# Layer 1 attention: TensorE's order of keys, score units and weighing written out step by step

**Profiler page.** The page is one execution under the profiler, slowest core; times in us unless marked ns, Lnnn a source line. Parts: engine busy times, 40 slices in busy tenths (PEclk is TensorE's granted clock), DMA queues, the critical chain, the costliest instruction groups (busy, mean ns, idle before and its releaser), DMA issues. The chain is left out here.

```text
span 1725.6 us, 27244 instructions
## 1 busy us (share of the span) xinstructions
PE 1626.4 (94%) x8810; PEld 1219.4 (71%) x8810; DVE 1080.4 (63%) x2489; ACT 847.3 (49%) x1592; POOL 714.2 (41%) x741
## 2 busy tenths in 40 slices
PE   6899998999988999999999999899989999999998
PEld 5688887888767667767667767587745555568887
DVE  3656568999738677777677777345766776410222
ACT  3465565443326555555555555443245565653321
POOL 1212223444647566666566665376101111222221
PEclk9999999999999999999999999999989999999999
DMA  8522333220200000000000000373522422231111
GB/s 249 183 90 62 97 90 82 62 66 23 78 15 7 20 19 32 19 19 26 19 19 32 19 19 19 112 234 101 167 48 54 88 64 58 52 102 55 49 49 49
DMA packets 113020, 114.16 MB, mean 66 GB/s; under 512 B 39776, under 2 KB 72000, under 8 KB 112896
## 3 DMA queue, kind: packets, MB, share of 16 engines
q1 hardware_dynamic: 110592, 108.40, 22.3%
q10 hardware_dynamic: 2304, 4.20, 0.7%
HBM read 83.97 MB, written 28.44 MB: 65 GB/s over the span
## 5 line engine op out<-in xcount | busy, mean ns | idle before, releaser
L1474 ACT ACTIVATE a_p<-a_sm,a_nmax 128x640 f32<-128x640 f32 (+7 forms) x256 | 198.6, 777 | 141.0 <-DVE a_nmax L1435 139.4
L1517 POOL TENSOR_SCALAR a_p<-a_p,a_rinv 128x640 f32<-128x640 f32 (+7 forms) x256 | 190.6, 748 | 164.3 <-DVE a_rinv L1443 163.2
L1435 DVE CUSTOM_DVE_ANT_0 a_sm<-ps,maskb 128x640 f32<-128x640 f32 (+7 forms) x256 | 192.1, 751 | 97.0 <-PE ps L1379 95.1
L2371 DVE CUSTOM_DVE_ANT_0 ga_sm<-ps,strip 128x640 f32<-128x640 f32 (+1 forms) x224 | 163.2, 755 | 72.5 <-PE ps L2278 71.0
L2392 ACT ACTIVATE ga_pt<-ps 128x1024 f32<-128x1024 f32 (+1 forms) x192 | 147.8, 810 | 113.6 <-PE ps L2301 112.6
L1391 PE MATMUL ps<-ident,a_p 128*128 128x128 f32 x1152 | 172.5, 275 | 17.0 <-DVE a_pt L1450 16.8
L1391 PEld LDWEIGHTS ps<-ident,a_p 128*128 128x128 f32 x1152 | 135.4, 140 | 42.6 <-issue 16.9
L2432 POOL TENSOR_SCALAR_AFFINE_SELECT ga_pt<-ga_pt 128x512 f32<-128x512 f32 x64 | 40.6, 635 | 266.1 <-ACT ga_pt L2392 266.0
L1379 PE MATMUL ps<-kh,lq_qh 128*128 128x512 f32 (+4 forms) x384 | 128.6, 389 | 16.5 <-DVE a_nmax L1435 11.0
L952 DVE SCALAR_TENSOR_TENSOR idx<-ix_r,ix_sgc,idx 128x256 f32<-128x256 f32 (+6 forms) x105 | 90.8, 885 | 73.9 <-ACT ix_r L918 73.9
L1406 PE MATMUL ps<-a_pt,vst 128*64 128x512 f32 (+3 forms) x768 | 134.2, 492 | 1.8 <-DVE a_pt L1450 1.1
(11 more groups left out here) (315 smaller groups left out, 3976.6 us busy)
## 6 DMA issues: line engine op xcount, KB each, us to landing
idx<-ctx_d SPq DMA_DIRECT2D x32, 256.0 KB, 3.3
idx<-wvo_d SPq DMA_DIRECT2D x32, 256.0 KB, 4.0
ga_qst<-qkd SPq DMA_DIRECT2D x42, 128.0 KB, 4.3
f_wr<-in_L_ffn_w SPq DMA_DIRECT2D x18, 256.0 KB, 2.7
x<-in_L_attn_hidden_states SPq DMA_DIRECT2D x16, 256.0 KB, 4.4
op_wo<-in_L_attn_o_w SPq DMA_DIRECT2D x8, 512.0 KB, 4.9
ix_w<-in_L_attn_idx_wq_w SPq DMA_DIRECT2D x64, 64.0 KB, 1.9
ix_fo<-in_L_attn_o_w SPq DMA_DIRECT2D x8, 512.0 KB, 4.7
```

The lines of the kernel that those rows point to most:

```text
L1435: dve.tensor_tensor_reduce(out=in_row(sm[kind][:, 0:w], w), in0=in_banks(slots[kind], w), in1=in_row(maskb[:, MASK_OFF[t]:MASK_OFF[t + 1]] ...
L1474: act.activation(p[kind][:, v // 2 % 2, 0:w], sm[kind][:, 0:w], ACT.Exp, bias=nmax[:, v % 4:v % 4 + 1], scale=-1.0, accum_out=rsum[:, v % ...
L1517: pool.tensor_scalar(mine, mine, rinv[:, v % 4:v % 4 + 1], 1.0, ALU.mult, ALU.mult).then_inc(norm_done, 1)
L2371: dve.tensor_tensor_reduce(out=in_row(sm[kind][:, 0:w], w), in0=in_banks(slots[kind], w), in1=in_row(strip[:, S - w:], w), scale=-1.0, sca ...
```

**Timings so far.**

| | kernel before |
|---|---|
| time, median of 3 | 1732.19 us |
| the profiled execution, its time / its span | 1727.31 us / 1725.6 us |
| TensorE busy (matmul) | 1626.4 us, 94% |
| VectorE busy | 1080.4 us, 63% |
| ScalarE busy | 847.3 us, 49% |
| exponentials `ga_pt<-ps` (ScalarE, x192) | 147.8 us busy, first start 1262.2, last 1526.3 us |
| maxima `ga_sm<-ps,strip` (VectorE, x224) | 163.2 us busy, 72.5 us idle before them |
| keys (TensorE, x384) | 99.1 us busy, 1.7 us idle before them |
| score units (TensorE, x336) | 107.5 us busy, 18.2 us idle before them |

**Reference program.**

```python
def _L1_attn_ref(x, Wq, Wkv, Wo, bo):
    B, T, D = (1, 256, 512)          # t is read from x: 1024
    H, G = (32, 8)
    HD = D // H
    REP = H // G
    b, t, d = x.shape
    q = jnp.dot(x, Wq).reshape(b, t, H, HD).transpose(0, 2, 1, 3)
    kv = jnp.dot(x, Wkv).reshape(b, t, G, 2, HD).transpose(2, 3, 0, 1, 4)
    k, v = (kv[:, 0], kv[:, 1])
    ...                              # k and v repeated for the 4 heads of a group
    scores = jnp.einsum('bhqd,bhkd->bhqk', q, k)
    causal = jnp.triu(jnp.ones((t, t), dtype=bool), 1)
    scores = jnp.where(causal[None, None], -jnp.inf, scores)
    weights = jax.nn.softmax(scores * (1.0 / HD ** 0.5), axis=-1)
    ctx = jnp.einsum('bhqk,bhkd->bhqd', weights, v)
    ctx = ctx.transpose(0, 2, 1, 3).reshape(b, t, d)
    return jnp.dot(ctx, Wo) + bo
```

**Change tried.** TensorE's instruction order in the eight groups is written out call by call instead of being derived from `SHARE`. The units per step go from 4, 3, 2, 1, 4, 3, 4, 3, 4, 2, 1, 1 to 2, 2, 3, 3, 2, 2, 4, 2, 3, 3, 3, 3, and group 0 gets one more in each of its first four steps, so that units run eight ahead from there. `LEAD` is now only the number of units before the loop, which stays 4. Weighing moves: two in step 2, none in step 3. The maxima are still turned in step 9, but before its second keys instead of after them, and ScalarE copies them between the two exponentials of step 9.

```diff
--- before.py
+++ after.py
@@ -2184,13 +2184,14 @@
     RING = 3
     NB = NB1
     LAG = 2
-    LEAD = 3
+    LEAD = 4
+    TURN_AT = 9
     SCALE = HD1 ** -0.5
     KQ = KQ1
     STEPS = [(0, j) for j in range(4)] + [(1, j) for j in range(8)]
     NSTEP = len(STEPS)
     UNITS = UNITS1
-    SHARE = [4, 3, 2, 1, 4, 3, 4, 3, 4, 2, 1, 1]
+    CATCH_UP = 4
 
     def span(half, j):
 
@@ -2280,10 +2281,11 @@
                     ins.then_inc(scored, 1)
 
                 def turn(g):
-
+                    if g == G1:
+                        return
                     pe.wait_ge(max_done, START + (g + 1) * UNITS)
                     if g > 0:
-                        pe.wait_ge(exp_done[0], START + (g - 1) * NSTEP + NSTEP - LEAD + 1)
+                        pe.wait_ge(exp_done[0], START + (g - 1) * NSTEP + TURN_AT + 1)
                     pe.transpose(ps[0:UNITS, 0, 0:P], nmax[:, g % 2], ident[:, :]).then_inc(turned, 1)
 
                 def keys(g, s, p):
@@ -2295,7 +2297,7 @@
                         pe.wait_ge(nt_done, START + g + 1)
                     if g * NSTEP + s:
                         pe.wait_ge(exp_done[p], START + g * NSTEP + s)
-                    if s == NSTEP - LEAD + 1 and g + 1 < G1 and p == 0:
+                    if s == TURN_AT + 1 and g + 1 < G1 and p == 0:
                         pe.wait_ge(nt_done, START + g + 2)
                     for a in range(2):
                         ins = pe.matmul(ps[:, 2 * p + a, 0:q1 - q0], kst[0:KQ + 2, b, a, j * P:(j + 1) * P],
@@ -2319,41 +2321,120 @@
                                         skip_group_check=True)
                     ins.then_inc(weighed, 1)
 
-                lead = sum(SHARE[NSTEP - LEAD:])
-                for v in range(lead):
-                    score(1, v)
+                done, weighs = UNITS, -LAG
+
+                def next_score():
+                    nonlocal done
+                    if done < G1 * UNITS:
+                        score(done // UNITS, done % UNITS)
+                    done += 1
+
+                def next_weigh():
+                    nonlocal weighs
+                    if weighs >= 0:
+                        weigh(weighs // NSTEP, weighs % NSTEP)
+                    weighs += 1
+
+                def end_step(g, s):
+                    if g == 0 and s < CATCH_UP:
+                        next_score()
+                    if g == G1 - 1:
+                        k, n = divmod(s, 2 * DT)
+                        if n == 0:
+                            pe.wait_ge(ahead["low"], START + k + 1)
+                        half, i = divmod(n, DT)
+                        at = slice(half * HALF, (half + 1) * HALF)
+                        ins = mm3(pe, ps[:, 4 + 2 * k + half, :], (ahead["h"][:, k, i], ahead["l"][:, k, i]),
+                                  (xnh[:, i, at], xnl[:, i, at]), i == 0, i == DT - 1)
+                        if i == DT - 1:
+                            ins.then_inc(ahead["hidden"], 1)
+
+                for v in range(LEAD):
+                    next_score()
                 for g in range(G1):
-                    done = lead
-                    for s in range(NSTEP):
-                        later = g + 1 if s < NSTEP - LEAD else g + 2
-                        first = done if s < NSTEP - LEAD else done - UNITS
-                        units = range(first, first + SHARE[s]) if later < G1 else range(0)
-                        done += SHARE[s]
-                        keys(g, s, 0)
-                        one, two = (len(units) + 1) // 3, (len(units) + 1) // 3 + len(units) // 3
-                        for v in units[:one]:
-                            score(later, v)
-                        keys(g, s, 1)
-                        for v in units[one:two]:
-                            score(later, v)
-                        if s == NSTEP - LEAD and g + 1 < G1:
-                            turn(g + 1)
-                        if g * NSTEP + s >= LAG:
-                            weigh((g * NSTEP + s - LAG) // NSTEP, (g * NSTEP + s - LAG) % NSTEP)
-                        for v in units[two:]:
-                            score(later, v)
-                        if g == G1 - 1:
-                            k, n = divmod(s, 2 * DT)
-                            if n == 0:
-                                pe.wait_ge(ahead["low"], START + k + 1)
-                            half, i = divmod(n, DT)
-                            at = slice(half * HALF, (half + 1) * HALF)
-                            ins = mm3(pe, ps[:, 4 + 2 * k + half, :], (ahead["h"][:, k, i], ahead["l"][:, k, i]),
-                                      (xnh[:, i, at], xnl[:, i, at]), i == 0, i == DT - 1)
-                            if i == DT - 1:
-                                ins.then_inc(ahead["hidden"], 1)
-                for s in range(NSTEP - LAG, NSTEP):
-                    weigh(G1 - 1, s)
+                    keys(g, 0, 0)
+                    keys(g, 0, 1)
+                    next_score()
+                    next_score()
+                    next_weigh()
+                    end_step(g, 0)
+                    keys(g, 1, 0)
+                    next_score()
+                    keys(g, 1, 1)
+                    next_score()
+                    next_weigh()
+                    end_step(g, 1)
+                    keys(g, 2, 0)
+                    next_score()
+                    keys(g, 2, 1)
+                    next_score()
+                    next_weigh()
+                    next_score()
+                    next_weigh()
+                    end_step(g, 2)
+                    keys(g, 3, 0)
+                    next_score()
+                    keys(g, 3, 1)
+                    next_score()
+                    next_score()
+                    end_step(g, 3)
+                    keys(g, 4, 0)
+                    keys(g, 4, 1)
+                    next_score()
+                    next_weigh()
+                    next_score()
+                    end_step(g, 4)
+                    keys(g, 5, 0)
+                    next_score()
+                    keys(g, 5, 1)
+                    next_score()
+                    next_weigh()
+                    end_step(g, 5)
+                    keys(g, 6, 0)
+                    next_score()
+                    next_score()
+                    keys(g, 6, 1)
+                    next_weigh()
+                    next_score()
+                    next_score()
+                    end_step(g, 6)
+                    keys(g, 7, 0)
+                    keys(g, 7, 1)
+                    next_score()
+                    next_weigh()
+                    next_score()
+                    end_step(g, 7)
+                    keys(g, 8, 0)
+                    next_score()
+                    keys(g, 8, 1)
+                    next_weigh()
+                    next_score()
+                    next_score()
+                    end_step(g, 8)
+                    keys(g, 9, 0)
+                    next_score()
+                    next_weigh()
+                    next_score()
+                    turn(g + 1)
+                    next_score()
+                    keys(g, 9, 1)
+                    end_step(g, 9)
+                    keys(g, 10, 0)
+                    next_score()
+                    next_weigh()
+                    next_score()
+                    next_score()
+                    keys(g, 10, 1)
+                    end_step(g, 10)
+                    keys(g, 11, 0)
+                    next_score()
+                    next_weigh()
+                    next_score()
+                    keys(g, 11, 1)
+                    next_score()
+                    end_step(g, 11)
+                for n in range(weighs, G1 * NSTEP):
+                    weigh(n // NSTEP, n % NSTEP)
 
             @block.vector
             def _(dve):
@@ -2407,9 +2488,9 @@
                 for g in range(G1):
                     for s in range(NSTEP):
                         exponential(g, s, 0)
+                        if s == TURN_AT and g + 1 < G1:
+                            take_shift(g + 1)
                         exponential(g, s, 1)
-                        if s == NSTEP - LEAD and g + 1 < G1:
-                            take_shift(g + 1)
                         if s == LAG - 1 and g > 0:
                             take_ctx(g - 1, 1)
                         if s == 3 + LAG:
```

**Forecast.** The prediction took the hand-over between TensorE's fixed order and VectorE's maxima as the limit. Of 3.7 us at best it credited 2 us a group, about 14 us over seven groups, took off 12 us: 1720 us, range 1705 to 1736.

**Effect.** Run time went down by 1.1%.

The changed kernel takes 1709.93 us (median of 6 runs, 1706.84 to 1714.09) against 1730.65 us (6 runs) for the kernel before on the same chip: ratio 0.9892, 95% interval 0.9873 to 0.9912, so 1.1% faster. The profiled execution took 1713.11 us with a span of 1711.4 us. In it the stretch from the first exponential of the changed loop to the first one of its last step went from 263.9 us (1262.2 to 1526.1) to 248.6 us (1260.9 to 1509.5). So the two profiled executions differ by 14.2 us and their loops by 15.2 us, less than the 20.7 us between the medians: the profiled execution of the changed kernel is slower than its median, that of the kernel before faster.

What follows compares the result with a forecast made beforehand.

Steps and rivals of the forecast that it cites:

- The sum: Per group: steps 9 to 11 take 0.7 us more, the other steps up to 4.4 us less, net 3.7 us at best.
- The limit is the hand-over between TensorE and VectorE.: Attention loop, over 180 us: VectorE waits 52.2 us for scores, fixed-order TensorE 12.5 us for maxima; no engine is full.
- The units are badly spread.: Steps 4 to 8 hold 18 units in 16.00 us, steps 9 to 11 only 4 in 7.35 us, VectorE 54% busy.
- 3.7 at best: Net gain in us for one group from the new unit counts, if VectorE's pace alone holds the other steps.
- 0.89 us a unit, VectorE's pace.: Time per score unit in steps 4 to 8 (VectorE 77% busy), used to price units moved between steps.
- I credit 2 us a group: Gain per group credited after allowing for TensorE nearly occupied and ScalarE's gap in step 9; seven groups, about 14 us.
- The prediction's way to end slower: Later turn and blocked second keys stall ScalarE some 1.5 us in seven groups, VectorE gains nothing: 1742 us.
- the later turn: Step 9: maxima turned after the first exponential (0.81 us), holding back the second keys; ScalarE gap about 1 us.

**Why the prediction was right.**

The prediction was 1720 us, 1705 to 1736, faster with a chance of 0.62. Measured were 1709.93 us, 20.7 us below the kernel before on that chip, where 12 us had been forecast. Direction and range hold, the gain was put too low. The sum rested on the counts of units per step alone, and by themselves these brought almost nothing; the part that brought the most, the order inside the steps, stood in the sum only as a cost. That the forecast came near is in part luck.

Two terms are used below. A group's time runs from its first exponential to that of the next group. A gap is time in which no matmul and no weight load of TensorE shows.

**The main cause.** In the kernel before, TensorE, which runs its instructions in order, stood still at score units whose PSUM slot VectorE had not yet freed; there are two slots, and unit n needs maximum n-2. Five groups took 167.8 us with 13.3 us of gaps. With the change they take 156.3 us with 3.5 us of gaps, so 9.8 of the 11.5 us are gaps that are gone. An undisturbed group falls from 33.4 to 30.1 us and has no gap left; of its 3.4 us, 2.6 were gaps and 0.8 stood in the busy rows, which can hide part of a wait (30.9 us of them before, 30.05 us after, for the same instructions). The number that shows the cause: halving VectorE's work on the maxima took the kernel before from 33.4 to 30.7 us a group and to 1708.96 us (ratio 0.9879), as fast as the change (0.9892), while the same cut in the changed kernel took a group only from 30.1 to 29.6 us.

**"The limit is the hand-over between TensorE and VectorE."** Right for the kernel before, by the same pair of runs. The Trainium skill, page "Perfetto Trace Analysis", section "Optimization Strategies", advises to optimize the engines that TensorE idles for. That agrees with the halved maxima in the kernel before, and the trace of the change adds that reordering TensorE alone reached the same time.

**"The units are badly spread."** Right, and not enough. The sum said that steps 9 to 11 would grow by 0.7 us and the others lose up to 4.4 us. Measured: steps 9 to 11 from 7.5 to 7.8 us, the others from 25.9 to 22.3 us, a net 3.3 to 3.4 us against "3.7 at best". But the new counts alone, with the old order inside the steps, gave a ratio of 0.9986 (0.9971 to 1.0) and 32.9 us a group. The missing 2.8 us a group is the order inside the steps. Undone one at a time, the two weighs in step 2 cost 1.0 us a group, the order of steps 10 and 11 0.8 us, the early turn 0.8 us, together 2.6 of the 2.8 us. Each time a gap of TensorE came back: 0.82 us in step 3, 0.68 us in step 11, 0.79 us behind the turn. The counts are needed too: moving two units from the last steps back to long ones cost 1.4 us a group and 8 us in all. And old counts in an order of the new style took 1757.43 us. So counts and order do not add up as two separate gains.

**"0.89 us a unit, VectorE's pace."** The price fitted in the last three steps (9 units in 7.8 us) and was too high in the others, which lost 5 units and 3.6 us instead of 4.4. The reason did not carry over: once the order is right, VectorE's pace no longer bounds the loop, as the halved maxima show. That TensorE's own work does is argued from its missing gaps and not shown.

**The step that was mis-sized** is "I credit 2 us a group". It measured 3.3 us in an undisturbed group, 2.5 us on average over groups 1 to 6 of the profiled execution, where a new wait (below) took some back, and 0.1 us in group 0, which takes on the extra units. The prediction had subtracted for the turn before the second keys, which was to leave ScalarE a gap of about 1 us. The gap is there: in 1300 to 1480 us ScalarE waits 5.1 us for the turn in six places, 0.9 us each at most. No cost of it shows. The early turn is a gain instead: with it put back behind the second keys the kernel took 1717.49 us, because the next keys need the bank that ScalarE must first copy out, and TensorE waited 0.79 us there. The prediction's way to end slower speaks of "the later turn"; the turn comes earlier, 1.40 us behind the first exponential of step 9 instead of 1.65 us.

**What the prediction did not see.** The change opened a new wait. VectorE's reciprocal of an earlier group's row sums stands behind the 25th maximum. With the units eight ahead its turn comes 16.7 us behind a group's first exponential instead of 20.2 us, while the sums land at 16.7 to 18.8 us (17.4 to 18.6 us before). So VectorE stood for their DMA in three groups, 5.6 us together, and those groups took 31.7, 31.0 and 33.3 us instead of 30.1. In the worst one TensorE stood 1.45 us, and then its granted clock was 0.68 over 5 us, so that part of that stretch ran at 1.2 instead of 2.4 GHz. With the reciprocal seven maxima later the five groups took 150.8 instead of 156.3 us and the kernel 1708.06 us (ratio 0.9876, 0.9851 to 0.99). This beats the kernel before, but the interval overlaps that of the change.

**The eight units ahead** did not pay by themselves. With the old counts and order, the deeper lead alone gave 1742.53 us, 0.9% slower, and brought the same wait for the sums (5.9 us in four groups). Its share within the full change was not isolated: with the new counts 25 of a group's 32 units stand ahead of the turn of step 9, so a lead of at least seven is needed.

From the first exponential of the last step to the end the changed kernel takes 201.9 us, the one before 199.5 us. None of these 2.4 us is work or waiting that the change put behind the loop. In 0.9 us the second exponential of that step comes later, since a weigh now stands before its keys. The rest goes with the clock: between 1515 and 1520 us, behind the loop, the profiled execution had a granted clock of 0.74. From the last exponential of all, executions with such a dip took 200.7 to 200.8 us and those without 199.2 to 199.3 us, the changed kernel with the late reciprocal among these.

**What to carry to other kernels.**

Where one engine runs several jobs in a fixed order, look at its gaps and at which instruction stands behind each, not at busy shares: the cure is an order in which every instruction's input or slot is free when its turn comes. Counts per step and the place inside the step must be tuned together, and each place can be checked alone, by undoing it and reading the step times. When a loop gets denser, look for waits that had slack before, such as a small DMA-fed instruction in the middle of a busy engine's stream.

**What the runs showed of the hardware.**

- A weigh of 512 columns took 1.06 us with eight rows of 128x32 matmuls (four heads) and 1.05 us with four (two heads). The products of different heads write different 32-partition strips, so two heads left out saved nothing. The Trainium skill, page "TensorE: Matmul & The Clock Gate", section "Part 3: Packing small matmuls — row/col tiling", says that matmuls at different tile positions run at the same time in the array; the trace agrees.
- A gap of 1.45 us on TensorE, in a stream otherwise nearly without gaps, was followed by a granted clock of 0.68 over 5 us, with 16 matmuls where 32 ran in the next 5 us. That group took 3.3 us more than an undisturbed one. A gap of 1.34 us two groups earlier was followed by 1.00, and that group took 1.6 us more. With eight ahead alone the clock dipped too (0.66 over 10 us), yet the kernel before, with 13.3 us of gaps in five groups, showed 1.00 throughout 1300 to 1480 us. So a short wait can be followed by a loss greater than its length, but not every one is; what decides is not shown.
- The rows of the same 48 score matmuls of a group are busy for 15.0 us in the kernel before, 14.0 us in the changed one and 13.7 us with halved maxima. TensorE's busy time is thus no measure of its work alone.
